# A chain of products with a 5120 x 5120 matrix: which blocks are turned in the first sweep, and where the blocks are kept

## What was changed

The turned blocks of sweep 0 are now the whole of row 0 (ten blocks) and blocks 5 to 9 of row 1; the other diagonal blocks are not turned, but loaded in sweep 1 when first used. A turn is done in two halves, before two successive natural blocks, through two PSUM banks where it had four. As soon as sweep 0's chunk is there, the turned blocks of its column are also multiplied for sweep 1 (NEXT, within sweep 0's steps), for blocks 0 to 8 of row 0 and 5 to 8 of row 1; sweep 1 leaves these 13 out. The ten diagonal buffers are gone: there are 18 slots in one ring, and a diagonal block is held in its slot from its first use on. x lies at the start in slots 16 and 17, which are given out last.

```diff
-SLOTS = 8
+SLOTS = 18
+X_SLOTS = (16, 17)
-EARLY = (5, 6, 7, 8, 9)
-EARLY_LOADS = {(4, 3): 5, (5, 3): 6, (6, 5): 7, (7, 5): 8, (8, 5): 9}
-KEPT_LOADS = {(0, 3): 0, (0, 4): 1, (0, 6): 2, (1, 1): 3, (1, 4): 4, (2, 3): 5, (3, 3): 6, (4, 3): 7, (5, 3): 8, (6, 3): 9}
+EARLY = {0: range(0, NC), 1: range(5, NC)}
+def done_early(i, j):
+    return i in EARLY and j in EARLY[i] and j < NC - 1
...
-            js = [i] + ahead[::-1] + done
+            js = [j for j in [i] + ahead[::-1] + done if not done_early(i, j)]
...
+    early, waiting = {}, []
+    for i in range(NC):
+        rows = [r for r in EARLY if i in EARLY[r]]
+        natural = [j for j in range(NC) if j not in rows]
+        starts = {1 + 4 * q: r for q, r in enumerate(rows)}
+        turning = []
         for at, j in enumerate(natural):
+            if at in starts:
+                r = starts[at]
+                early[r, i] = load(1, r, i)
+                turns.append(dict(I=r, J=i, buf=early[r, i], steps=[]))
+                turning += [(at, len(turns) - 1, 0), (at + 1, len(turns) - 1, 1), (at + 2, len(turns) - 1, 2)]
+            while turning and turning[0][0] <= at:
+                _, t, what = turning.pop(0)
+                r = turns[t]["I"]
+                if what < 2:
+                    turns[t]["steps"].append(len(steps))
+                    add(0, i, i, r, TURN, "slot", turns[t]["buf"], t, what)
+                else:
+                    add(0, i, i, r, THIS, "turned", turn=t)
+            add(0, i, i, j, THIS, "slot", load(0, i, j))
+            if at >= 3 and waiting and i < NC - 1:
+                add(0, **waiting.pop(0))
+        waiting += [dict(k=r, i=r, j=i, part=NEXT, source="slot", buf=early[r, i]) for r in rows if done_early(r, i)]
+    for st in waiting:
+        add(0, **st)
+    kept_bufs = {r: early[r, r] for r in EARLY if r in EARLY[r]}
...
-        slot = min(range(SLOTS), key=lambda q: -1 if held[q] is None else bufs[held[q]]["last"])
+        slot = min(range(SLOTS), key=lambda q: (-1 if q in X_SLOTS else -2) if held[q] is None else bufs[held[q]]["last"])
...
                 if part == TURN:
-                    for r in range(TC):
-                        if st["turn"] > 0:
-                            pe.wait_ge(turn_row_copied, (st["turn"] - 1) * TC + r + 1)
+                    for r in (2 * st["half"], 2 * st["half"] + 1):
+                        row = st["turn"] * TC + r
+                        if row >= 2:
+                            pe.wait_ge(turn_row_copied, row - 1)
                         for q in range(TC):
-                            last = nc.tensor.transpose(turn_banks[r][:, q * P:(q + 1) * P], a[:, q, r * P:(r + 1) * P], eye_sb[:])
+                            last = nc.tensor.transpose(tr[r % 2][:, q * P:(q + 1) * P], a[:, q, r * P:(r + 1) * P], eye_sb[:])
```

More of the change, by code:

```diff
@@ L96, in blocks_of @@
         done, ahead = order[:k], order[k + 1:]
-        if s == 0:
-            js = list(range(NC))
-        elif s == 1:
-            js = [i] + ahead[::-1] + done
+        if s == 1:
+            js = [j for j in [i] + ahead[::-1] + done if not done_early(i, j)]
         elif s < SWEEPS - 1:
@@ L104, in blocks_of, with add @@
             js = list(range(i, NC))
-        yield k, i, js, done if 0 < s < SWEEPS - 1 else []
+        yield k, i, js, done if s < SWEEPS - 1 else []
 def plan():
-    steps, bufs, issue, turns = [], [], [], []
-    def add(s, k, i, j, part, source, buf=None, turn=None, squared=False):
+    steps, bufs, turns = [], [], []
+    def add(s, k, i, j, part, source, buf=None, turn=None, half=None, squared=False):
         steps.append(dict(sweep=s, I=i, J=j, part=part, n=s * NC + k, source=source, buf=buf, turn=turn,
-                          squared=squared))
+                          half=half, squared=squared))
         q = len(steps) - 1
@@ L134, in load @@
         bufs.append(dict(kind="load", s=s, I=i, J=j))
-        issue.append(("slot", len(bufs) - 1))
         return len(bufs) - 1
[L140 to L144, removed]
-        for at, j in enumerate(natural):
[L146 to L162, removed]
@@ new lines, in plan @@
+    early, waiting = {}, []
[4 more added lines that the diff above has]
+        turning = []
+        for at, j in enumerate(natural):
+            if at in starts:
[14 more added lines that the diff above has]
+                add(0, **waiting.pop(0))
+        assert not turning
+        waiting += [dict(k=r, i=r, j=i, part=NEXT, source="slot", buf=early[r, i]) for r in rows if done_early(r, i)]
@@ L170, in plan @@
                 kept = i == j
-                if s == 1 and i == 0 and j in early:
-                    own = early[j]
-                else:
-                    own = None if kept else load(s, i, j)
-                here = "kept" if kept else "slot"
+                if kept:
+                    if i not in kept_bufs:
+                        kept_bufs[i] = load(s, i, j)
+                    own = kept_bufs[i]
+                elif s == 1 and (i, j) in early:
+                    own = early[i, j]
+                else:
+                    own = load(s, i, j)
                 both = j in shared and this_w == next_w and SETTLED <= k < SETTLED_END
@@ L178, in plan @@
                 if both:
-                    add(s, k, i, j, BOTH, here, own, squared=this_w)
+                    add(s, k, i, j, BOTH, "slot", own, squared=this_w)
                 elif next_first:
-                    add(s, k, i, j, NEXT, here, own)
+                    add(s, k, i, j, NEXT, "slot", own)
                     later.append((at + LAG_SQUARE, dict(k=k, i=i, j=j, part=THIS, source="slot", buf=own, squared=True)))
@@ L185, in plan @@
                     this = own
-                    if this_w and not (own is not None and next_w):
+                    if this_w and (kept or not next_w):
                         bufs.append(dict(kind="square", of=own, I=i))
@@ L191, in plan @@
                     else:
-                        add(s, k, i, j, THIS, "slot" if this is not None else here, this, squared=this_w)
+                        add(s, k, i, j, THIS, "slot", this, squared=this_w)
                     if j in shared:
@@ L217, in plan @@
         b["loads"] = loads[slot]
-    return steps, bufs, issue, turns, ends
+    return steps, bufs, turns, ends
 def layers_kernel(nc, out, Anat, At, x, weights, vecs, diag, par, eye):
@@ L225, in layers_kernel @@
     AX = mybir.AxisListType
-    steps, bufs, issue, turns, ends = plan()
+    steps, bufs, turns, ends = plan()
     n_chunks = SWEEPS * NC
@@ L237, in layers_kernel @@
             if bufs[buf]["kind"] == "square":
-                squares.append((bufs[buf]["of"], st["I"], buf, None))
+                squares.append((bufs[buf]["of"], buf, None))
             else:
                 before = [q for q in range(k) if steps[q]["buf"] == buf]
-                squares.append((buf, None, buf, before[-1] if before else None))
+                squares.append((buf, buf, before[-1] if before else None))
     def row_chunk(n):
@@ L297, in layers_kernel @@
         slot_sb = [sb(f"slot{q}", [P, TC, C]) for q in range(SLOTS)]
-        diag_sb = [sb(f"diagonal{i}", [P, TC, C]) for i in range(NC)]
         feats = sb("features", [P, NT, 3, D])
@@ L330, in layers_kernel @@
         tr = [ps(f"transposed{q}", [P, C]) for q in range(2)]
-        turn_banks = [acc_next[0], acc_next[1], tr[0], tr[1]]
+        xT_banks = [acc_next[0], acc_next[1], tr[0], tr[1]]
         slot_loaded = [sem(f"slot{q}_loaded") for q in range(SLOTS)]
-        diag_loaded = [sem(f"diagonal{i}_loaded") for i in range(NC)]
         inputs_loaded = sem("inputs_loaded")
@@ L365, in vec4 @@
             return v_sb[:, v, :].unsqueeze(1).to_broadcast([P, TC, D])
-        x_parts = [(diag_sb[NC - 2][:].rearrange("p t (q d) -> p (t q) d", d=D), slice(0, BLOCK // D)),
-                   (diag_sb[NC - 1][:].rearrange("p t (q d) -> p (t q) d", d=D)[:, 0:NT - BLOCK // D, :], slice(BLOCK // D, NT))]
+        x_parts = [(slot_sb[X_SLOTS[0]][:].rearrange("p t (q d) -> p (t q) d", d=D), slice(0, BLOCK // D)),
+                   (slot_sb[X_SLOTS[1]][:].rearrange("p t (q d) -> p (t q) d", d=D)[:, 0:NT - BLOCK // D, :], slice(BLOCK // D, NT))]
         def x_tiles(first, end):
@@ L391, in _ @@
             sp.dma_start(par_sb[:], par).then_inc(inputs_loaded, 16)
[L392 to L397, removed]
+            for k, b in enumerate(bufs):
+                if b["kind"] != "load":
                     continue
-                b = bufs[k]
                 if b["before"] is not None:
@@ L404, in _ @@
                         sp.wait_ge(rowsums_done, rowsum_of_buf[b["before"]] + 1)
+                elif b["slot"] in X_SLOTS:
+                    sp.wait_ge(e_ready, NT // 8)
                 source = Anat if b["s"] == 0 else At
@@ L413, in _ @@
                     act.wait_ge(x_transposed, 2 * g + h + 1)
```

(16 more changed lines are left out.)

## What the kernel has to compute

```python
h = adj @ (adj.T @ e)                      # layer 0, e from x by two small dense products
w = adj * adj                              # layer 1 (left_weights is adj, too)
for W, b in ((W0, b0), (W1, b1), (W2, b2)):
    x = w @ x
    x = x @ W.T + b
Ax = A @ x                                 # layer 2
neigh = adj @ features                     # layer 3
deg = sum(adj, axis=1) + 1
```

## Baseline

| | |
|---|---|
| median of 3 runs | 1420.29 us (1418.92 to 1420.38) |
| span of the profiled execution | 1417.5 us |
| PE / PEld / DVE / ACT / POOL busy | 96% / 38% / 35% / 31% / 4% |
| HBM read | 431.71 MB, 305 GB/s over the span |
| blocks loaded: natural, transposed to slots, transposed to diagonal buffers | 85, 315, 10, 1024 KB each |
| chain that ended last | PE 84%, DMA 9%, DVE 6% |
| DMA share in slices 1 to 13 of 40 (tenths) | 9999999999998 |
| the same, slices 14 to 40 | 855777667776477768577769893 |

### Its profile

How to read it: one execution, slowest core, us unless ns; L and a number is a source line. 1 busy time by engine, 2 the same in 40 slices (tenths; PEclk the granted TensorE clock), 3 DMA queues, 4 the chain that set the end, 5 groups by cost and what they waited for, 6 DMA issues and landing times.

```text
span 1417.5 us, 13704 instructions
## 1 busy us (share of the span) xinstructions
PE 1362.7 (96%) x5728; PEld 539.9 (38%) x5728; DVE 499.5 (35%) x734; ACT 438.6 (31%) x341; POOL 50.6 (4%) x55
## 2 busy tenths in 40 slices
PE   7987899999999998999999999999999999999997
PEld 5332343333333333444334444333333344434443
DVE  4997798542322222110011010232112533123334
ACT  1110122102244465555466555445563000000000
POOL 0000000010100000000000000000000000000001
PEclk8999899999999999999999999999999999999999
DMA  9999999999998855777667776477768577769893
GB/s 380 409 421 421 421 420 373 342 421 421 421 368 315 301 190 201 274 265 270 233 225 280 276 287 237 175 267 252 284 219 332 212 276 266 280 227 402 344 398 136
DMA packets 65404, 433.91 MB, mean 306 GB/s; under 512 B 12224, under 2 KB 12608, under 8 KB 12736
## 3 DMA queue, kind: packets, MB, share of 16 engines
q1 hardware_dynamic: 60064, 431.73, 80.0%
q10 hardware_dynamic: 5280, 1.31, 0.4%
HBM read 431.71 MB, written 1.31 MB: 305 GB/s over the span
## 4 chain that ended last, share of the span: by engine, by line
PE 84%; DMA 9%; DVE 6%; issue 1%; POOL 1%; SPq 0%; POOLq 0%; DVEq 0%
PE acc L539 37%; PE acc_next L528 24%; PE acc_next L539 15%; DMA slot<-in_A_natural 6%; PE nat L562 3%; DVE rowsums_then_x3T L672 2%; DMA slot<-in_A_transposed 2%; PE nat L564 1%; PE nat L570 1%; POOL row_rstd L460 1%; PE acc_next L513 1%; PE transposed L513 0%; PE nat L480 0%; PE transposed L549 0%; DMA par_sb<-in_par 0%
## 5 line engine op out<-in xcount | busy, mean ns | idle before, releaser
L539 PE MATMUL acc<-slot,features 128*64 128x512 f32 x2648 | 617.2, 606 | 28.8 <-DMA slot<-in_A_natural 18.9
L444 ACT ACTIVATE slot<-slot 128x2048 f32<-128x2048 f32 x180 | 342.1, 1908 | 426.4 <-DMA slot<-in_A_transposed 183.3
L528 PE MATMUL acc_next<-slot,features 128*128 128x512 f32 x792 | 344.7, 594 | 0.0
L539 PEld LDWEIGHTS acc<-slot,features 128*64 128x64 f32 x2648 | 184.5, 139 | 400.7 <-issue 335.3
L539 PE MATMUL acc_next<-slot,features 128*64 128x512 f32 x1008 | 237.2, 596 | 0.0
L528 PEld LDWEIGHTS acc_next<-slot,features 128*128 128x128 f32 x792 | 148.8, 190 | 186.7 <-issue 185.9
L672 DVE TENSOR_REDUCE rowsums_then_x3T<-slot 128x4 f32<-128x2048 f32 x85 | 191.2, 2282 | 28.7 <-DMA slot<-in_A_natural 28.1
L683 DVE TENSOR_TENSOR acc_sb<-acc,partial 128x512 f32<-128x512 f32 x45 | 31.1, 692 | 447.4 <-PE acc_next L528 280.8
L539 PEld LDWEIGHTS acc_next<-slot,features 128*64 128x64 f32 x1008 | 71.3, 137 | 141.7 <-issue 139.9
L685 DVE COPY acc_sb<-acc 128x512 f32<-128x512 f32 x25 | 17.2, 690 | 244.0 <-PE acc L539 244.0
L460 POOL TENSOR_TENSOR row_rstd<-row_square_sum,minus_half 128x4 f32<-128x4 f32 x50 | 50.3, 1007 | 1363.5 <-DVE row_square_sum L594 1363.5
(11 more groups left out here) (73 smaller groups left out, 405.1 us busy)
## 6 DMA issues: line engine op xcount, KB each, us to landing
slot<-in_A_transposed SPq DMA_DIRECT2D x315, 1024.0 KB, 5.0
slot<-in_A_natural SPq DMA_DIRECT2D x85, 1024.0 KB, 13.7
diagonal<-in_A_transposed SPq DMA_DIRECT2D x10, 1024.0 KB, 15.9
out<-features ACTq DMA_DIRECT2D x10, 128.0 KB, 7.7
diagonal<-in_x SPq DMA_DIRECT2D x1, 1024.0 KB, 5.1
diagonal<-in_x SPq DMA_DIRECT2D x1, 256.0 KB, 5.5
weights_sb<-in_weights SPq DMA_DIRECT2D x2, 112.0 KB, 4.9
vectors_sb<-in_vecs SPq DMA_DIRECT2D x1, 160.0 KB, 4.5
```

What stands on the lines that cost most here:

```text
L444: nc.scalar.activation(slot_sb[bufs[dst]["slot"]][:], source[:], ACT.Square).then_inc(squares_done, 1)
L528: last = nc.tensor.matmul(bank[:], feats[:, st["J"] * TC + q, low:low + 2, :].rearrange("p b d -> p (b d)"), a[:, q, :], start=NEXT in fir ...
L539: last = nc.tensor.matmul(bank[half, :], x_op[:, st["J"] * TC + q, :], a[:, q, :], start=part in first and q < 2, stop=ends_here and q >= 2)
```

## Forecast, written ahead of the run

TensorE was taken to bound most of the span, but not sweep 0. Minus 22 us for moved products, minus 0 to 8, plus perhaps 2 for bandwidth in sweep 1, gave 1395 us, between 1385 and 1409.

## Measured

The kernel now needs 1.8% less time.

The changed kernel takes 1395.47 us (median of 4 runs, 1394.29 to 1396.9) against 1420.34 us before (4 runs); the ratio is 0.9824, 95% interval 0.9806 to 0.9843. The prediction was 1395 us, between 1385 and 1409.

The account below looks back on a forecast made before the run.

Parts of the forecast that it names:

- the main reason: Sweep 0: 13 products of sweep 1 move onto blocks already arrived, where TensorE loses 30 us or more; sweep 1 shortens by 22 us.
- predicted at 22 us: Sweep 1: shorter by the 22 us of the 13 moved products, and as TensorE is the path there, this reaches the end.
- such waits: Sweep 1: perhaps 2 us added where its rows 2 to 4 need all the bandwidth.
- a term of 0 to 8 us: End of sweep 0 and start of sweep 1: a further gain of 0 to 8 us beside the 22.
- a few more: Start of sweep 1: a few us gained beyond the 22, from the stretch there.
- 410 loads and 15 turns: Whole kernel: the change keeps all 410 loads, 15 turns and every product.
- A term was superfluous: VectorE: First five chunks of sweep 0: VectorE's row sums and copies come to 22 us, slightly above TensorE, costing 5 us or so.
- The forecast of 267 to 272 us: Sweep 0 should end at 267 to 272 us, about where it did before.
- 231 us of work: Sweep 0: TensorE then has 231 us of work from 30 us on.
- The way to a slower kernel: 15 turns and early products wait 2 us each for VectorE, loads fall behind in sweep 1: 1428 us; slower 0.06.

## Looking back

### Why the prediction was right

The time was right to half a microsecond, and the main reason held: products of sweep 1 are done in sweep 0 while its loads come in. That it was right to half a microsecond is luck. Some terms of the sum were off by 3 to 7 us, and they cancelled.

**The main cause.** Sweep 0 has to bring in 100 blocks at 421 GB/s, 2.49 us each, so 249 us, while TensorE's products, turns and projections came to an estimated 209 us at full pace (100 blocks of 1.70 us, 33 us of turns, 6.6 us of projections). So it ends with its loads. TensorE had room in it, and the change puts 13 products of sweep 1 there, on blocks that are already in SBUF. With 11 of them (18.8 us of work) left out altogether the kernel took 1394.6 us, with all of them 1395.5 us (0.9822 and 0.9824 of the kernel before's time): there they are free. TensorE's waits for natural blocks were 15.2 us without them and 1.0 us with them. With all 13 put back into sweep 1, and all else as changed, it took 1409.9 us against 1419.5 us of before: the moved products are some 15 us of the 25.

**The size of that term was predicted at 22 us, and it is 14 to 16.** 13 x 1.71 us = 22.3 us leave sweep 1. But the two products with chunk 8 are done after sweep 0's last natural block, not within its waits, and cost 3.4 us there, of which 0.9 us comes back as the wait for the last projection that they cover. And sweep 1, relieved of them, waits for its own loads: at 300 to 350 us there are 218 matmul records in place of the 236 of an undisturbed stretch, 18 x 0.212 = 3.8 us. That leaves 22.3 - 3.4 + 0.9 - 3.8 = 16.0 us, and in the traces sweep 1's last chunk comes 15.9 us sooner with the products early (506.2 against 522.1 us). The prediction allowed 2 us for such waits. Against the kernel before, which had 226 records there, they are 8 x 0.212 = 1.7 us, so that term was about right; against the kernel with the products put back, whose choice of blocks had removed them, they are the 3.8 us. With 9 products early in place of 13 these waits are gone and the kernel took 1396.6 us: the last four products are worth 1 to 2 us together.

**That the loads never stop is worth 6 us.** The prediction had it within a term of 0 to 8 us: sweep 0 was to end 0 to 5 us sooner, and the rest was "a few more" from the start of sweep 1. With the ring of 18 slots and the turn in halves, but the old choice of blocks and no early products, the kernel took 1413.0 us against 1419.5, and sweep 0's last chunk came at 265.4 us against 272.1. In the kernel before, the loads ran at 388 GB/s from 180 to 260 us and 374 from 260 to 300, where up to 5 of its 8 slots were held for sweep 1: the first of these alone is 80 x (421 - 388) / 421 = 6.3 us of loading. With sweep 0's loads confined to 10 slots the rate fell to 390 GB/s from 30 to 100 us, 5.2 us of loading, and the sweep's end moved by 5.5 us. So in these two cases, one late in the sweep and one at its start, a microsecond of loading lost was about a microsecond of time. With the ring alone the loads slowed down as well, but only from about 245 us on, and that cost the sweep nothing. What part of the 6 us would come from the turn in halves or the order of the loads, without the slots, wasn't run by itself.

**A term was missing: which blocks are turned.** The prediction counted 410 loads and 15 turns before and after, and took that for no change; its "few more" from the start of sweep 1 had no cause beside it. But the change also moves loads: the first two chunks of sweep 1, which have the fewest products to a load, need 5 loads where they needed 13. That alone gave about 3 us. The medians are 1409.9 and 1413.0 us, with intervals that overlap, but in the traces sweep 1's last chunk comes 3.0 us sooner, and there are 238 in place of 222 matmul records at 300 to 350 us.

**A term was superfluous: VectorE.** Its row sums and copies were to cost 5 us in the first five chunks. VectorE is indeed busy 71.0 of the 80 us from 100 to 180 us, but the last row sum of sweep 0 waits for its load at 259.95 us, and no matmul waited for VectorE in the sweep after its first, so this lateness is made up before the end. The forecast of 267 to 272 us for the end of sweep 0, against 265.7, has its error at least in part here: without the 5 us, the prediction's own 231 us of work from 30 us on end at 261 us, and the loads decide.

**The way to a slower kernel,** 1428 us, did not happen. The turns on two banks and the early products were to wait for copies and for chunks that VectorE delivers late; the turns cost 32.5 us of matmul time and waited for no copy, and neither did the products.

In sum, by the medians and with 0.9824 x 1419.5 = 1394.5 us for the changed kernel on the chip of these runs: 6.4 us (1419.5 to 1413.0, loads that don't stop) + 3.2 (to 1409.9, fewer loads where they are scarce) + 15.4 (to 1394.5, products in free time) = 25.0 us, against 24.9 us measured directly. The parts hold for this order of steps: taken in another, the choice of blocks and the products could share their 18.6 us otherwise.

### What to carry to other kernels

In a kernel that streams the same data several times, draw up for each sweep, and within it for each chunk, the time of its loads and the time of its products. Where the loads are the longer, products of a later sweep on data at hand are free up to the difference, and past it they only uncover the next stretch that lacks loads, so move loads and products together, and stop there. Enough buffers are those with which the load queue never stops in the stretch that it bounds: 12 for this sweep did nearly what 18 do, 10 cost it 5.5 us. And after any change to the allotment, look through the whole program for the smallest distance between a slot's last use and its next: four pairs of one step cost some 37 us here.

### What was not expected of the hardware

The granted clock of the kernel before was 0.91 of full speed from 100 to 180 us, in the midst of the sweep. TensorE in order of time there:

```profile
109.05 1.94 PE L539 MATMUL acc<-slot,features 128*64 128x512 f32 x8 [1.92 <-DMA slot<-in_A_natural]
...
163.80 3.68 PE L539 MATMUL acc<-slot,features 128*64 128x512 f32 x8 [3.30 <-DMA slot<-in_A_natural]
```

After a wait of 1.92 us the next block took 1.94 us, after one of 3.30 us it took 3.68: the lower level, 1.2 GHz in place of 2.4. After the waits of 6.7 to 6.9 us with 10 slots the next block took 3.3 to 3.7 us, too. The changed kernel has no such wait in sweep 0 (beyond the 1.5 us before its first block none is over 0.74 us), and its clock there is 1.00 from 100 us on. This is no extra part of the gain: with the ring alone TensorE still waited 14.9 us for natural blocks, each at most 1.4 us, the clock was 1.00 from 100 us on, and the sweep ended with its loads all the same.

The loads kept 421 GB/s for 230 us and more beside TensorE, VectorE and ScalarE at work. The Trainium skill, in "DMA: Bandwidth & Descriptors", section "Where 436 GB/s comes from", gives a ceiling of 435 GB/s for the 16 ports into SBUF, which the trace agrees with. The same section holds that reads from HBM are bound at about 358 GB/s a core, half of what two cores share. This one core, at work alone, exceeded that from 30 to 260 us, so for a core alone the measurement decides; no run here has a second core at work beside it.
